# Other step costs and head starts for the planner of a four-layer cross-attention kernel

**Profiler page.** The page is one execution under the profiler, slowest core; times in us unless marked ns, Lnnn a source line. Parts: engine busy times, 40 slices in busy tenths (PEclk is TensorE's granted clock), DMA queues, the critical chain, the costliest instruction groups (busy, mean ns, idle before and its releaser), DMA issues. The chain is left out here.

```text
span 3208.8 us, 61900 instructions
## 1 busy us (share of the span) xinstructions
PE 3007.4 (94%) x24016; PEld 2447.6 (76%) x24016; DVE 1534.3 (48%) x4057; ACT 1545.4 (48%) x3403; POOL 874.9 (27%) x991
## 2 busy tenths in 40 slices
PE   7999999989999999876999999799999999999996
PEld 5788888778888878655888888667777777777785
DVE  4654457674666565442101010376555565555553
ACT  4555566565555565351222222246555555555543
POOL 2221224332233323221000000442344333343232
PEclk8999999999999999887999999899999999999997
DMA  9744444755456553725676665464254544454332
GB/s 172 105 59 59 59 65 86 98 82 69 63 77 85 77 83 68 181 45 195 207 242 193 206 204 183 99 93 59 45 83 77 79 66 63 71 78 71 49 47 37
DMA packets 394607, 319.34 MB, mean 100 GB/s; under 512 B 151711, under 2 KB 378271, under 8 KB 394303
## 3 DMA queue, kind: packets, MB, share of 16 engines
q1 hardware_dynamic: 371062, 276.77, 47.2%
q0 software_dynamic: 8272, 23.73, 2.7%
q10 hardware_dynamic: 14981, 14.89, 1.6%
HBM read 134.33 MB, written 37.22 MB: 53 GB/s over the span
## 5 line engine op out<-in xcount | busy, mean ns | idle before, releaser
L1094 DVE TENSOR_REDUCE a_maxima<-a_bank 128x2 f32<-128x512 f32 (+2 forms) x576 | 342.6, 646 | 162.9 <-PE a_bank L715 162.3
L945 ACT ACTIVATE a_prob<-a_bank 128x512 f32<-128x512 f32 (+1 forms) x640 | 337.4, 602 | 104.1 <-PE a_bank L735 102.2
L945 ACT ACTIVATE c_prob<-c_bank 128x512 f32<-128x512 f32 (+1 forms) x512 | 264.7, 598 | 164.2 <-PE c_bank L735 163.7
L981 ACT ACTIVATE b_group_hidden<-b_bank,b_b 128x256 f32<-128x256 f32 x312 | 131.0, 471 | 421.8 <-PE b_bank L803 421.8
L1094 DVE TENSOR_REDUCE c_maxima<-c_bank 128x2 f32<-128x512 f32 (+1 forms) x448 | 262.0, 638 | 136.2 <-PE c_bank L715 135.1
L803 PE MATMUL b_bank<-b_group_xt,b_w 128*128 128x256 f32 x1248 | 284.5, 381 | 0.8 <-DVE b_group_xt L1135 0.8
L848 PE MATMUL a_bank<-a_causal_b,keep_identb 128*128 128x256 bf16 (+1 forms) x768 | 243.3, 317 | 40.0 <-DMA a_qs<-a_shift 35.2
L787 PE MATMUL b_bank<-b_w,b_group_hidden 128*128 128x256 f32 x1248 | 275.8, 379 | 0.9 <-ACT b_group_hidden L981 0.9
L787 PEld LDWEIGHTS b_bank<-b_w,b_group_hidden 128*128 128x128 f32 x1248 | 237.0, 190 | 33.5 <-ACT b_group_hidden L981 1.3
L803 PEld LDWEIGHTS b_bank<-b_group_xt,b_w 128*128 128x128 f32 x1248 | 235.8, 191 | 32.1 <-DVE b_group_xt L1135 1.2
L1140 DVE TENSOR_TENSOR b_group_y<-b_bank,b_b 128x512 f32<-128x512 f32 x39 | 27.0, 692 | 364.4 <-PE b_bank L787 364.4
(11 more groups left out here) (239 smaller groups left out, 6466.0 us busy)
## 6 DMA issues: line engine op xcount, KB each, us to landing
b_w<-in_L_xattn_e_w SPq DMA_DIRECT2D x78, 1024.0 KB, 7.1
a_qs<-a_parts_q SPq DMA_DIRECT2D x384, 128.0 KB, 4.3
c_qs<-c_parts_q SPq DMA_DIRECT2D x288, 128.0 KB, 3.9
a_ks<-a_parts_k SPq DMA_DIRECT2D x192, 128.0 KB, 5.0
c_ks<-c_parts_k SPq DMA_DIRECT2D x96, 128.0 KB, 6.2
b_group_x<-sorted_in SPq DMA_DIRECT2D x39, 256.0 KB, 6.3
sorted_out<-b_group_y ACTq DMA_DIRECT2D x39, 256.0 KB, 4.8
sorted_in<-a_zeros SPq DMA_DIRECT2D x8, 1024.0 KB, 10.3
```

The costliest lines, as they stand in the source:

```text
L945: act.activation(prob[0:rows, first:first + cols], bank[0:rows, 0, 0:cols], ACT.Exp, scale=SCALE).then_inc(k.own(s), 1)
L981: ins = act.activation(hidden[:, f, :], bank[:, 0, j * S:(j + 1) * S], ACT.Gelu, bias=b1[:, f:f + 1])
L1094: v.tensor_reduce(maxima[:, q:q + qn, h:h + n].rearrange("p q h -> p h q"), bank[:, 0, 0:cols].rearrange("p (j q n) -> p j q n", j=n, q=qn ...
```

**Timings so far.**

- time, median of 3: 3210.64 us (3207.5 to 3212.24)
- profiled execution, its own time / span: 3210.64 us / 3208.8 us
- TensorE (PE) matmuls, busy: 3007.4 us, 94%, 24016 instructions
- VectorE (DVE): 1534.3 us, 48%
- ScalarE (ACT): 1545.4 us, 48%
- GpSimd (POOL): 874.9 us, 27%
- mean granted TensorE clock: 0.968

**Computes.**

```python
# block 0: pre-norm, causal self-attention, cross-attention, feed-forward
x = x + mha(ln1(x), ln1(x), causal=True) @ m_proj          # attention 0
x = x + mha(ln2(x), ctx) @ c_proj                          # attention 1
x = x + relu(ln3(x) @ f_w1 + f_b1) @ f_w2 + f_b2           # l0_ff
# block 1: post-norm, causal self-attention, cross-attention, mixture of experts
x = ln1(x + attn(x, x, causal=True))                       # attention 2
x = ln2(x + attn(x, ctx))                                  # attention 3
x = ln3(x + moe(x))                                        # router, best 2 of 8 experts, gelu
# block 2: post-norm, masked self-attention, cross-attention, feed-forward
x = ln1(x + mha(x, x, mask))                               # attention 4
x = ln2(x + mha(x, ctx))                                   # attention 5
x = ln3(x + relu(x @ ff_w1 + ff_b1) @ ff_w2 + ff_b2)       # l2_ff
# block 3: post-norm cross-attention
x = ln(x + mha(x, ctx))                                    # attention 6
# every attention: softmax(q k^T / 4) v for 16 heads
```

**Modification.** Two things that only the planner reads are replaced: the duration that it takes for a pv step (1.3, 1.74 and 0.87 us become 1.13, 1.35 and 0.5 us for causal, other self- and cross-attention), and the whole table of head starts. The steps, their dependences and their instructions are the same; stage b has no head starts and no pv step. The diff, whole:

```diff
--- before.py
+++ after.py
@@ -347,7 +347,7 @@
                       bank=bank, prob=prob)
         if g % 2:
             i, pv, raw, probs = g // 2, ("bank", ("pv", g // 2) + lab), ("raw", (g // 2,) + lab), [("prob", (g - 1,) + lab), prob]
-            plan.step("tensor", "pv", b, at, i, us=1.3 if at in CAUSAL else 1.74 if at in SELF else 0.87,
+            plan.step("tensor", "pv", b, at, i, us=1.13 if at in CAUSAL else 1.35 if at in SELF else 0.5,
                       after=[("exp", b, at, (g - 1, len(units) - 1)), ("exp", b, at, (g, len(units) - 1)), ("value", b, at)], behind=[("pv", b, at, i - 1)] if i else [],
                       takes=["bank", "raw"], gives=["prob0", "prob1"] + (["values"] if g == H // 4 - 1 else []),
                       bank=pv, prob0=probs[0], prob1=probs[1], values=values, raw=raw)
@@ -434,27 +434,20 @@
           "outs": ("out", "add"), "ffs": ("ff", "relu"), "gains": ("bias", "gain", "shift")}
 STAGE_OF = {kind: stage for stage, kinds in STAGES.items() for kind in kinds}
 NORM_OF = {"l0_1": 0, "l0_2": 1, "l0_3": "l0_ff", "l1_0": 2, "l1_1": 3, "l1_3": 4, "l2_1": 5, "l2_2": "l2_ff", "l2_3": 6}
-AHEAD = {"a": {("ends", 0): 4.6, ("ends", 1): 11.9, ("ends", 2): 2.1, ("ends", 3): 0.7, "ends": 0.2,
-               ("enters", "a"): 1.6, ("enters", 1): 1.6, ("enters", 3): 3.8, "enters": -4.9, ("ffs", "l0_ff"): 6.4,
-               "ffs": -2.5, ("gains", "l0_ff"): -5.8, ("gains", "l1_2"): -0.8, ("gains", 0): -10.6, ("gains", 1): -9.7,
-               ("gains", 2): 4.1, ("gains", 3): -0.2, "gains": 1.9, ("maxima", 0): -0.2, ("maxima", 3): 0.3,
-               ("norms", "l1_2"): -1.1, ("norms", 0): -1.4, ("norms", 1): -3.0, ("norms", 3): 2.4, "norms": 2.2,
-               ("outs", "l0_ff"): -0.1, ("outs", 0): 5.9, ("outs", 1): 0.2, ("outs", 2): 6.4, ("outs", 3): 0.3,
-               "outs": -0.9, ("projs", 0): -0.6, ("projs", 1): -1.1, ("projs", 2): 2.9, ("projs", 3): -0.4, "projs": 0.9,
-               ("pvs", 0): -12.2, ("pvs", 1): -0.2, ("pvs", 2): -0.2, ("pvs", 3): 0.2, ("scores", 0): 0.3, "scores": 0.1,
-               ("shifts", 0): 5.2, ("shifts", 1): 12.8, ("shifts", 3): 0.6, ("turns", "l0_ff"): 1.2,
-               ("turns", "l1_2"): 1.5, ("turns", 1): 13.2, ("turns", 2): 1.7, ("turns", 3): 2.1, "turns": 1.2,
-               ("values", 0): 22.9, ("values", 1): 1.6, "values": -0.4},
-         "c": {("ends", 4): -4.0, ("ends", 5): 10.2, ("ends", 6): -4.4, "ends": 3.0, ("enters", "c"): -2.3,
-               ("enters", 5): -0.4, ("enters", 6): 0.2, "ffs": -2.7, ("gains", "l2_ff"): 8.3, ("gains", "l3"): 4.7,
-               ("gains", 4): 2.2, ("gains", 5): -0.9, ("gains", 6): -10.1, "gains": -14.7, ("maxima", 4): -1.7,
-               ("maxima", 5): 4.4, ("maxima", 6): 0.5, "maxima": -0.4, ("norms", "l3"): -14.9, ("norms", 4): -1.5,
-               ("norms", 5): -1.5, ("norms", 6): 3.3, "norms": -0.2, ("outs", "l2_ff"): -4.3, ("outs", 4): 0.1,
-               ("outs", 5): -6.8, "outs": 22.9, ("projs", 5): 2.6, "projs": -2.6, ("pvs", 4): 5.0, ("pvs", 5): 6.4,
-               ("pvs", 6): 1.1, "pvs": -1.6, ("scores", 4): -8.2, ("scores", 5): 0.3, "scores": 27.4, ("shifts", 5): 3.0,
-               ("shifts", 6): 2.9, "shifts": 25.3, ("turns", "l2_ff"): -4.7, ("turns", 4): -3.8, ("turns", 5): 12.3,
-               ("turns", 6): -2.7, "turns": 4.5, ("values", 4): -1.4, ("values", 5): 8.1, ("values", 6): 14.2,
-               "values": 1.0}}
+AHEAD = {"a": {("shifts", 0): 0.1, ("shifts", 1): 2.4, ("shifts", 2): 0.3, ("shifts", 3): 0.8, ("shifts", "l0_ff"): -1.0,
+               "ends": 0.3, ("ends", 1): 1.3, ("ends", 3): 0.3, "enters": -0.6, ("enters", 1): -0.1, ("enters", 3): -4.9,
+               "ffs": 8.0, "gains": -1.7, ("gains", 2): 7.6, "norms": 0.7, ("norms", 1): -0.7, ("norms", 3): 3.7,
+               ("norms", "l0_ff"): -0.6, "outs": -0.7, ("outs", 0): 0.2, ("outs", 1): 0.3, ("outs", 2): 7.9,
+               ("outs", 3): -0.1, "projs": 0.8, ("projs", 0): -0.4, ("projs", 1): -1.8, ("projs", 3): -0.4,
+               ("projs", "l0_ff"): -0.6, "pvs": -1.0, ("pvs", 0): 0.5, ("pvs", 2): -0.2, ("pvs", "l0_ff"): 0.5,
+               "scores": 0.1, ("scores", 2): 0.3, "turns": -0.6, ("turns", 1): 3.1, "values": -0.4, ("values", 0): 2.9,
+               ("values", 1): -0.2},
+         "c": {"shifts": 0.8, ("shifts", 4): 4.7, ("shifts", 5): -0.3, ("shifts", 6): 1.1, "ends": 0.1,
+               ("ends", 4): -0.3, ("ends", 6): -0.1, "enters": 0.7, ("enters", 4): -0.3, ("enters", 6): 0.2, "ffs": -0.7,
+               ("ffs", 6): 0.5, ("maxima", 5): -0.2, "gains": -4.3, ("gains", 4): -0.1, ("gains", "l2_ff"): -0.4,
+               "norms": -0.1, ("norms", 4): -0.2, ("norms", 5): 1.2, "outs": 0.5, ("outs", 5): 0.6, ("outs", 6): 0.2,
+               ("outs", "l2_ff"): 0.2, "projs": 0.3, "pvs": -0.1, "scores": 1.3, ("scores", 6): -0.3, "turns": 0.1,
+               ("turns", 5): -0.3, ("turns", 6): 0.1, ("turns", "l2_ff"): -0.3, "values": -0.1, ("values", 5): 2.0}}
 
 
 def ahead_of(phase):
```

**Effect.** Change in run time: +0.65%.

| | before | changed |
|---|---|---|
| time, median | 3212.24 us (3207.5 to 3216.61, 5 runs) | 3231.46 us (3224.88 to 3242.9, 5 runs) |
| profiled execution, span | 3208.8 us | 3229.7 us |
| stage a, to the first TensorE instruction of stage b | 1481.5 us | 1505.2 us |
| stage b | 572.5 us | 572.2 us |
| stage c | 1154.8 us | 1152.3 us |

The ratio of the times is 1.0065, with a 95% interval of 1.0045 to 1.0087: the change makes the kernel about 19 us slower. In the two traces all of it lies in stage a (23.7 us); stage c, whose order of work changed as thoroughly, is level. Stage b ends, and stage c begins, at 2054 us in the kernel before, later than the rounded 2020 us given above.

A forecast was written before the change was run, and what follows sets the result against it. The prediction took TensorE as the bound where the change acts. Added waits of 13 us (steady stage a), 12 us (steady stage c) and 10 us (fill, drain, tail) made 35 us, hence about 3245 us, range 3195 to 3310 us.

The forecast's parts named there:

- TensorE is the bound, and stage b doesn't move: Steady stages a and c: TensorE busy 1103 of 1140 us and 802 of 840 us; stage b is not replanned.
- The new pv costs are too short for the chip, so the planner keeps a pace that the chip doesn't: Stages a and c: cross-attention pv planned at 0.5 us, traced 1.00 us; plan 4.4 us shorter, the chip's sequence not.
- Small head starts let age decide more often, so TensorE waits longer for operands, 13 us more in steady stage a, 12 us in steady stage c and 10 us at the ends: Stages a and c: steps placed too early wait for operands on in-order TensorE, 35 us added in all.
- TensorE's total work should stay: Whole kernel: TensorE's work stays at 3007 of 3209 us; only its 201 us of idle time can move.
- A shorter pv in the plan puts more work between a shift's store and its use, 3173 us: Steady stages a and c: transfers land earlier, half of 75 us idle goes, 3173 us; chance of faster 0.22.
- the three terms: TensorE's added waits: 13 us in steady stage a, 12 us in steady stage c, 10 us in fill, drain and tail.
- the third term: Fill, drain and tail together: 10 us of added TensorE waits.

**Why the time came near the forecast, and why the reasons for it were wrong.**

**The main cause.** The change gives stage a another order of the same work, and that order is slower: with the new costs and head starts in stage a alone the kernel took 3232.11 us, as long as with the whole change (3231.46 us). In stage a TensorE's idle time stayed (121 and 119 us) and its busy time rose by 25.9 us, and about half of the rise is matmuls at half clock. The order comes from a greedy planner whose result jumps when any of its numbers moves, and each of the five re-planned kernels tried was slower than the old one: with one planner cost moved from 0.87 to 0.88 us and nothing else, the time rose from 3210.78 to 3250.48 us (ratio 1.011 to 1.0153), more than the change under study cost (19 us); and with the planner told the pv durations that the trace shows, it rose by 35 us. That the old head starts had been searched for with the old numbers, so that any other numbers lose what the search had won, would explain this; it is inferred and not shown.

The new costs alone cost 82 us (33 us of it in stage a, 51 us in stage c by the traces), the new head starts of stage a alone 63 us, and both together 19 us. In stage c the new costs cost 51 us with the old head starts and nothing with the new ones, so there the new head starts do fit the new costs. In stage a the pair loses 24 us in one trace and 30 us in another, against 6, 31 and 33 us for old head starts with other costs: there it fits no better than these.

By the planner's own arithmetic this could have been seen. With the new costs the old order of stage a would be 1377.3 us long, the new order 1396.8 us: the new pair loses 19.5 us even under the new numbers, and on the chip it lost 23.7 us. The arithmetic isn't exact, though: with pv steps at the durations of the trace it has the new order 33 us longer in stage a and 17 us in stage c, and in stage c the chip took no longer.

**"TensorE is the bound, and stage b doesn't move": right.** Stage b took 572.5 and 572.2 us, and TensorE is busy for 92% of stage a in both.

**"The new pv costs are too short for the chip, so the planner keeps a pace that the chip doesn't": the step that failed.** The observation was right (a planned 0.5 us against 1.00 us in the trace), but the error of a cost isn't what decides. Told about 1.0 us for that step and matching values for the others, the planner made a kernel that took 3248.51 us; the old, less exact 0.87 us gives 3213.74 us in the same session. The cost is a knob of the search as much as the head starts are.

**"Small head starts let age decide more often, so TensorE waits longer for operands, 13 us more in steady stage a, 12 us in steady stage c and 10 us at the ends": wrong in place and kind.** The idle time of stage a was 121 us before and 119 us after, of which 37 and 38 us between 100 and 1240 us, and stage c took 1154.8 and 1152.3 us. The changed kernel waits in other places: between 100 and 1240 us TensorE stood still for 0.7 us or more 17 times before (at most 4.8 us) and 15 times after (at most 4.6 us).

**"TensorE's total work should stay": wrong, and it is where the loss sits.** The same instructions of stage a were busy for 1360.4 us before and 1386.3 us after. Of these 25.9 us about 14 us are the granted clock. Between 100 and 1240 us it fell to half, 1.2 GHz, seven times: six times at a wait of 1.2 to 4.6 us and once at a cluster of 0.7, 0.8 and 0.5 us. Before it fell three times, at waits of 2.3, 3.8 and 4.8 us, while waits of 2.6, 3.0 and 3.0 us were followed by no fall. So the changed kernel has no more long waits than the old one, and its clock falls more often after them; what decides it isn't shown. The clock lost there is 20.5 us against 8.5 us before. Extra matmuls in those waits brought it to 6.8 us, took some 14.5 us off TensorE's own busy time and 8.2 us off the stage (1505.2 to 1497.0 us).

The other 11 us of busy time aren't half clock, and they spread over many kinds of steps, none with more than about 5 us. They aren't the changes between pv and other steps either, for each of which the planner adds 0.1 us: TensorE makes 214 of them in stage a before and 204 after. Most of them are probably waits in another guise. The profile gives a matmul a tail that the next one overlaps (in the trace with filled waits a 128x256 matmul lasts 0.28 us, and the next one starts 0.12 us after its start), and the first part of a wait lies under that tail and counts as busy. The profile lists 67 waits of TensorE in stage a before and 87 after, in about the same sum. An estimate from the two traces: over the full-clock matmuls that stand right before an idle stretch, what their start-to-start time less the idle time exceeds the median of their kind by sums to 11 us before and to 19 us both in the changed kernel and with the waits filled, so some 8 of the 11 us.

**"A shorter pv in the plan puts more work between a shift's store and its use, 3173 us": not borne out in the time.** The new costs with the old head starts made the kernel 82 us slower. In stage c of the changed kernel the wait for the shift rows did shrink, in its steady part (2083 to 2923 us) from 20.4 us to one wait of 2.8 us, in the whole stage from 24.8 to 13.5 us, and the stage took as long as before all the same:

```profile
PE c_bank L728 <- DMA c_qs<-c_shift: 2.8, 1, 2.8
```

**The size.** The forecast was 33 us above the measured times of before, the loss 19 us. The time fell within the stated range by luck: 35 us happened to be the size by which orders of this planner differ. Of the three terms, all of added waiting, none was right. Steady stage a got 1 us of idle time for the forecast 13 us; stage c, for its 12 us, became no longer at all; and the fill and drain of stage a, in the third term, had 3 us less idle time than before. A bound on the spread of re-planned orders would have been the better ground: five re-planned kernels lie 19, 35, 40, 63 and 82 us above the old order, none below.

**What to carry to other kernels.**

Where a greedy scheduler makes the order, its costs and priorities are one tuned set: compare a new set with a control in which one number moves by a hair, before any story is told about what the numbers mean. Correcting costs of such a set, without searching the rest again, can lose like an arbitrary change: here the corrected costs lost 35 us, and a hair's change 40 us. And when TensorE is the bound, look at its busy time too: waits that are no longer in sum, but fall in other places, can cost clock and so lengthen the work behind them, as here, where idle time fell by 2 us and busy time rose by 26 us.

**What the runs showed of the hardware.**

The granted clock makes a wait cost more than its length. After the 4.6 us wait, eight small router matmuls took 1.82 us in place of 1.01 us. Extra matmuls that compute nothing of use, 23.8 us of them in TensorE's waits, made the stage 8.2 us shorter (one trace each; two traces of one and the same order were 6.1 us apart). The Trainium skill, "TensorE: Matmul & The Clock Gate", section "HAM oscillation — how this bites in real kernels", advises for thin matmuls to do all K tiles of one tile before the loop waits for a transfer, so that TensorE's clock stays up. On what a wait for a transfer does to the clock the trace agrees, with the clock at 0.83 of full in the 20 us behind that wait and 1.00 with the wait filled.

VectorE's normalisation in stage c, the same 160 instructions, slowed from 462 to 619 ns in the mean (line, engine, tiles, count, busy us and mean ns; before, then the changed kernel):

```profile
L1076 DVE TENSOR_SCALAR c_tok<-c_tok,c_moments,c_rstd 128x256 f32<-128x256 f32 x160 | 67.2, 462 | 44.1 <-POOL c_rstd L1286 43.9
```

```profile
L1069 DVE TENSOR_SCALAR c_tok<-c_tok,c_moments,c_rstd 128x256 f32<-128x256 f32 x160 | 92.5, 619 | 33.6 <-POOL c_rstd L1279 33.4
```

Only their place among the other engines' work changed. It goes with the order and not with the single execution: the kernels that keep stage c's old order have 456 and 463 ns, the one with the new order and fillers in stage a again 619 ns. The median is 407 ns in both and the longest 1.4 us, so a part of them is stretched and the rest is not. VectorE isn't the bound there, and the stage didn't lengthen; what slowed them wasn't tried.
